# Attention and feed-forward on one core: the maximum over keys turned and spread by VectorE in 32x32 blocks

## The edit

TensorE's `turn_max` and `spread_max` are gone. VectorE transposes the 32x32 blocks of the block's maximum (the four groups of 32 partitions keep apart), reduces each run of 32 to one number, which leaves 32 partitions by 16 columns in each of the four groups, copies the four groups side by side onto the first 32 partitions, reduces over the four groups once for each destination group, and transposes a broadcast of the result, which gives every partition the maximum of each query. For even-numbered blocks the first two stages stand in the last step of the block and the last two in the first step of the next (ahead of its mask only after block 0); for odd-numbered blocks all four stand ahead of the first mask of the next block. Unit 13, the first of block 1, is folded into the maximum in its own step instead of one step later.

```diff
--- before.py
+++ after.py
@@ -96,7 +96,7 @@
         rev = sb("rev", [P, E], F32)
         minus_half = sb("minus_half", [P, TILES], F32)
         gates = sb("gates", [P, TILES], F32)
-        tile_max = sb("tile_max", [P, 4], F32)
+        tile_max = sb("tile_max", [P, W // 32], F32)
         sums = sb("sums", [P, 2], F32)
         inv_sum = sb("inv_sum", [P, 2], F32)
         stats2 = sb("stats2", [P, 2, 6], F32)
@@ -249,6 +249,8 @@
         block_max_ready = sem("block_max_ready")
         max_turned = sem("max_turned")
         tile_max_ready = sem("tile_max_ready")
+        max_gathered = sem("max_gathered")
+        max_joined = sem("max_joined")
         max_spread = sem("max_spread")
         shifted = sem("shifted")
         exp_hi_out = sem("exp_hi_out")
@@ -705,23 +707,6 @@
                                            (parts[0][:, k], parts[1][:, k]), k == 0, k == KC - 1)
                 mm.then_inc(scores_ready, 1)
 
-            def turn_max(b):
-                pe.wait_ge(block_max_ready, b + 1)
-                for i in range(4):
-
-                    at = (i if b < WIDE else i % 2 * 2 + i // 2) * P
-                    mm = pe.transpose(max_ps[:, i * P:(i + 1) * P], block_max[:, at:at + P], ident[:])
-                mm.then_inc(max_turned, 1)
-
-            def spread_max(b):
-                pe.wait_ge(tile_max_ready, b + 1)
-                at_least(pe, shifted, shifts_by_dve(UNITS * b - 1) if b else 0)
-                at_least(pe, shift_copied, b)
-                for i in range(4):
-                    t = i if b < WIDE else i % 2
-                    mm = pe.transpose(shift_ps[:, i * P:(i + 1) * P], tile_max[:, t:t + 1].to_broadcast([P, P]), ident[:])
-                mm.then_inc(max_spread, 1)
-
             def values(h):
                 c, u = divmod(h, UNITS)
                 tiles = key_tiles(h)
@@ -857,17 +842,12 @@
                 boundary = u == 0 and b % 2 == 0 and 0 < b < HALVES
                 if boundary:
                     values(s - DEPTH)
-                    turn_max(b - 1)
                 if s < ALL:
                     scores(s)
                 if s % 2 == 1 and 2 + s // 2 < UNITS:
                     prep_turn(2 + s // 2)
-                if u == 0 and b % 2 == 1 and b < HALVES:
-                    turn_max(b - 1)
                 if s == ALL + 1:
                     hidden(0, 0)
-                if u == 1 and 1 <= b <= HALVES:
-                    spread_max(b - 1)
                 if g is not None and g % 2 == 0 and u in (5, 7):
                     for t in range(2):
                         attention(g + (u == 7), t)
@@ -890,8 +870,6 @@
                     ranks(i)
                 if s >= DEPTH and not boundary:
                     values(s - DEPTH)
-                if s == ALL:
-                    turn_max(b - 1)
 
             for s in range(ALL + UNITS):
                 if s == 10:
@@ -1250,32 +1228,34 @@
                 dve.wait_ge(exp_out, h + 1)
                 lo(pT_lo[:, h % 3], slot(h), pT_hi[:, h % 3]).then_inc(dve_split, 1)
 
-            def max_steps(b, u):
+            def max_steps(b, taken):
+
 
                 def in_half(c, units):
                     return max(0, units - (1 if c % 2 == 0 else 0))
-                return sum(in_half(c, UNITS - 1) for c in range(b)) + in_half(b, u)
-
-            def keep_max(s):
+                return sum(in_half(c, UNITS - 1) for c in range(b)) + in_half(b, taken)
+
+            def keep_max(s, taken):
+
                 b, u = divmod(s, UNITS)
                 dve.wait_ge(masked, s + 1)
-                if u < 2:
-
-                    at_least(dve, tile_max_ready, b)
-                if b % 2 == 0 and u == 1:
+                if taken < 2:
+
+                    at_least(dve, max_spread, b)
+                if b % 2 == 0 and taken == 1:
                     so_far = slot(s - 1)
-                elif b % 2 == 1 and u == 0:
+                elif b % 2 == 1 and taken == 0:
                     dve.wait_ge(block_max_ready, b)
                     so_far = block_max[:]
                 else:
-                    dve.wait_ge(max_seq, max_steps(b, u))
+                    dve.wait_ge(max_seq, max_steps(b, taken))
                     so_far = max_ps[:]
                 if u == UNITS - 1:
                     at_least(dve, max_turned, b)
                     if b % 2 == 0:
                         at_least(dve, attn_freed, KC * (b - 1) if b else 0)
                     v.tensor_tensor(block_max[:], slot(s), so_far, ALU.max).then_inc(block_max_ready, 1)
-                elif b % 2 == 0 and u == 1:
+                elif b % 2 == 0 and taken == 1:
 
                     v.scalar_tensor_tensor(out=max_ps[:], in0=slot(s), scalar=LOWEST_MAX, in1=so_far,
                                            op0=ALU.max, op1=ALU.max).then_inc(max_seq, 1)
@@ -1300,12 +1280,43 @@
             query_lo(0, 1)
             statistics(5)
 
-            def maximum(b):
-                n = 4 if b < WIDE else 2
+
+
+            def turn_max(b):
+                dve.wait_ge(block_max_ready, b + 1)
+                at_least(dve, max_spread, b)
+                v.transpose(max_ps[:], block_max[:]).then_inc(max_turned, 1)
+
+            def quarter_max(b):
                 dve.wait_ge(max_turned, b + 1)
-                at_least(dve, max_spread, b)
-                v.tensor_reduce(tile_max[:, 0:n], max_ps[:].rearrange("p (t k) -> p t k", t=n), AX.X, ALU.max) \
+                v.tensor_reduce(tile_max[:], max_ps[:].rearrange("p (c k) -> p c k", k=32), AX.X, ALU.max) \
                     .then_inc(tile_max_ready, 1)
+
+            def join_max(b):
+
+                n = W // 32
+                m = n if b < WIDE else n // 2
+                dve.wait_ge(tile_max_ready, b + 1)
+                for i in range(4):
+                    v.tensor_copy(max_ps[0:32, i * n:(i + 1) * n], tile_max[i * 32:(i + 1) * 32]).then_inc(max_gathered, 1)
+                dve.wait_ge(max_gathered, 4 * b + 4)
+                for i in range(4):
+                    v.tensor_reduce(max_ps[i * 32:(i + 1) * 32, 4 * n:4 * n + m],
+                                    max_ps[0:32, 0:4 * n].rearrange("p (k c) -> p c k", c=m), AX.X, ALU.max).then_inc(max_joined, 1)
+
+            def spread_max(b):
+                n = W // 32
+                m = n if b < WIDE else n // 2
+                dve.wait_ge(max_joined, 4 * b + 4)
+                at_least(dve, shift_copied, b)
+                joined = max_ps[:, 4 * n:4 * n + m]
+                if m < n:
+                    joined = joined.unsqueeze(1).to_broadcast([P, 2, m])
+                    v.transpose(shift_ps[:].rearrange("p (i c k) -> p i c k", i=2, k=32),
+                                joined.unsqueeze(3).to_broadcast([P, 2, m, 32])).then_inc(max_spread, 1)
+                else:
+                    v.transpose(shift_ps[:].rearrange("p (c k) -> p c k", k=32),
+                                joined.unsqueeze(2).to_broadcast([P, n, 32])).then_inc(max_spread, 1)
 
             def shift(h):
                 c, u = divmod(h, UNITS)
@@ -1522,11 +1533,15 @@
                 shift_first = u == 0 and b % 2 == 0 or b == HALVES and u in (0, 2) or h == 0
                 if shift_here and shift_first:
                     shift(h)
-                if u == 0 and b % 2 == 0 and 1 <= b <= HALVES:
-                    maximum(b - 1)
+                if u == 0 and b % 2 == 0 and 0 < b < HALVES:
+                    turn_max(b - 1)
+                    quarter_max(b - 1)
+                    join_max(b - 1)
+                    spread_max(b - 1)
                 if s == UNITS:
 
-                    maximum(0)
+                    join_max(0)
+                    spread_max(0)
                 if s < ALL:
                     mask(s)
                 if u == 2 and b % 2 == 0 and 2 <= b <= WIDE:
@@ -1541,22 +1556,21 @@
                     query_lo(1, 0)
                 if s == UNITS:
                     prep_lo(1 + SHIFT_AT // 2)
-                if s == SHIFT_AT:
-                    keep_max(UNITS)
                 if s == SHIFT_AT + 1:
                     query_lo(1, 1)
                 if u == 12 and b % 2 == 1 and b < WIDE:
-                    keep_max(s)
+                    keep_max(s, u)
                     if b >= 3:
                         query_lo((b + 1) // 2, 0)
                     if 3 <= b < WIDE - 1:
                         query_lo((b + 1) // 2, 1)
-                if u == 0 and b % 2 == 1 and b > 1:
-                    maximum(b - 1)
                 if shift_here and not shift_first:
                     shift(h)
-                if s < ALL and (1 <= u < 12 or u == 0 and b % 2 == 1 and b > 1 or u == 12 and (b % 2 == 0 or b >= WIDE)):
-                    keep_max(s)
+                if u == 0 and b % 2 == 1 and b > 1:
+                    join_max(b - 1)
+                    spread_max(b - 1)
+                if s < ALL and (b % 2 == 0 and u > 0 or b % 2 == 1 and u < 12):
```

(4 more changed lines are left out.)

## The program it belongs to

```python
# x: (3327, 256) f32, adj: (3327, 3327) bool
def _L0_gnn_ref(neuron_states, adjacency, Wq, Wk, Wv):
    q = neuron_states @ Wq.T
    k = neuron_states @ Wk.T
    v = neuron_states @ Wv.T
    mask = adjacency.T
    scores = jnp.where(mask, q @ k.T, NEG)
    attn = jax.nn.softmax(scores, axis=1)
    attn = jnp.where(mask, attn, 0.0)
    return attn @ v
...
x = x + _L0_gnn_ref(_layernorm(x, axis=-1), adj, L0_gnn_Wq, L0_gnn_Wk, L0_gnn_Wv)
x = x + _L0_ffn_ref(_layernorm(x, axis=-1)[None], L0_ffn_router_w, L0_ffn_w1, L0_ffn_b1, L0_ffn_w2, L0_ffn_b2)[0]
```

## Baseline

| | |
|---|---|
| median of 3 runs | 702.79 us |
| the profiled execution | 702.72 us, span 700.9 us |
| TensorE matmul busy | 695.9 us (99%), 4083 instructions |
| VectorE busy | 499.1 us (71%), 931 instructions |
| ScalarE busy | 341.6 us (49%) |
| GpSimd busy | 337.6 us (48%) |
| granted TensorE clock | 1.0 in every stage |
| chain that ended last | TensorE 98%, VectorE 1% |

### Its profile

How to read it: one execution, slowest core, us unless ns; L and a number is a source line. 1 busy time by engine, 2 the same in 40 slices (tenths; PEclk the granted TensorE clock), 3 DMA queues, 4 the chain that set the end, 5 groups by cost and what they waited for, 6 DMA issues and landing times.

```text
span 700.9 us, 11425 instructions
## 1 busy us (share of the span) xinstructions
PE 695.9 (99%) x4083; PEld 605.8 (86%) x4083; DVE 499.1 (71%) x931; ACT 341.6 (49%) x636; POOL 337.6 (48%) x304
## 2 busy tenths in 40 slices
PE   8999999999999999999999999999999999999998
PEld 5788888888888888888888888888989999999998
DVE  5996767757677687777778777776878644574745
ACT  4666344343444344433443534434467855565552
POOL 4659493845657375662838456474675400000000
PEclk9999999999999999999999999999999999999999
DMA  8101111120211102110111201112032722222111
GB/s 273 47 16 34 53 35 31 51 74 20 64 31 61 45 22 74 34 62 30 49 47 41 84 20 60 32 64 76 16 122 90 271 91 91 77 91 76 61 46 46
DMA packets 32073, 45.70 MB, mean 65 GB/s; under 512 B 3984, under 2 KB 17040, under 8 KB 32016
## 3 DMA queue, kind: packets, MB, share of 16 engines
q1 hardware_dynamic: 32016, 44.97, 20.2%
HBM read 31.33 MB, written 13.63 MB: 64 GB/s over the span
## 4 chain that ended last, share of the span: by engine, by line
PE 98%; DVE 1%; issue 0%; ACT 0%; POOL 0%; DVEq 0%; POOLq 0%
PE score_ps L627 13%; PE score_ps L629 13%; PE score_ps L628 13%; PE attn_ps L741 10%; PE attn_ps L742 9%; PE attn_ps L746 9%; PE attn_ps L627 5%; PE attn_ps L629 5%; PE attn_ps L628 5%; PE max_ps L627 1%; PE max_ps L629 1%; PE max_ps L628 1%; PE qr_ps L780 1%; PE shift_ps L638 1%; PE qr_ps L800 1%; PE qr_ps L782 1%
## 5 line engine op out<-in xcount | busy, mean ns | idle before, releaser
L564 POOL TENSOR_TENSOR pT_lo<-ring,pT_hi 128x512 fp32r<-128x512 f32 x163 | 211.7, 1305 | 192.4 <-ACT ring L1014 192.4
L1013 ACT ACTIVATE pT_hi<-ring 128x512 fp32r<-128x512 f32 x169 | 106.2, 628 | 241.6 <-DVE ring L1314 220.3
L1201 DVE SCALAR_TENSOR_TENSOR ring<-edges_sb,score_ps 128x512 f32<-128x512 uint8 x169 | 115.7, 685 | 110.9 <-PE score_ps L629 98.7
L627 PE MATMUL score_ps<-qT_hi,xnT_hi 128*128 128x512 f32 (+1 forms) x470 | 168.1, 358 | 1.0 <-DVE ring L1201 0.5
L629 PE MATMUL score_ps<-qT_hi,xnT_lo 128*128 128x512 f32 (+1 forms) x470 | 166.2, 354 | 0.0
L628 PE MATMUL score_ps<-qT_lo,xnT_hi 128*128 128x512 f32 (+1 forms) x470 | 165.0, 351 | 0.0
L741 PE MATMUL attn_ps<-pT_hi,xn_hi 128*128 128x512 f32 (+1 forms) x310 | 118.8, 388 | 0.0
L742 PE MATMUL attn_ps<-pT_hi,xn_lo 128*128 128x512 f32 (+1 forms) x310 | 115.2, 376 | 0.0
L1014 ACT ACTIVATE ring<-ring 128x512 f32<-128x512 f32 x169 | 104.0, 616 | 0.0
L627 PEld LDWEIGHTS score_ps<-qT_hi,xnT_hi 128*128 128x128 f32 x470 | 88.3, 188 | 14.1 <-issue 1.1
L629 PEld LDWEIGHTS score_ps<-qT_hi,xnT_lo 128*128 128x128 f32 x470 | 88.3, 188 | 13.5
(11 more groups left out here) (209 smaller groups left out, 1119.4 us busy)
## 6 DMA issues: line engine op xcount, KB each, us to landing
edges_sb<-in_edges SPq DMA_DIRECT2D x26, 256.0 KB, 2.7
xhatT_out<-r_sb SPq DMA_DIRECT2D x26, 256.0 KB, 2.3
edges_sb<-in_edges SPq DMA_DIRECT2D x13, 320.0 KB, 2.9
x<-in_x SPq DMA_DIRECT2D x13, 256.0 KB, 2.8
x_out<-x SPq DMA_DIRECT2D x13, 256.0 KB, 2.0
qT_hi<-xhatT_out SPq DMA_DIRECT2D x13, 256.0 KB, 2.8
qT_lo<-xhatT_out SPq DMA_DIRECT2D x13, 256.0 KB, 3.1
ring<-x_out SPq DMA_DIRECT2D x13, 256.0 KB, 5.1
```

The source lines that it names most:

```text
L564: g.tensor_tensor(pT_lo[:, h % 3], slot(h), pT_hi[:, h % 3], ALU.subtract).then_inc(probs_split, 1)
L627: pe.matmul(out_ps, lhs[0], rhs[0], start=start, stop=False)
L1013: a.activation(pT_hi[:, h % 3], slot(h), ACT.Exp, scale=1 / TINY).then_inc(exp_hi_out, 1)
L1201: v.scalar_tensor_tensor(out=slot(s), in0=edges_here, scalar=1.0, in1=score_ps[s % 2][:], op0=ALU.subtract, op1=ALU.add).then_inc(masked, 1)
```

## Forecast, written ahead of the run

TensorE was taken to bound the kernel, busy 695.9 of 700.9 us. The sum was 702.8 - 11.4 + 0.6 + 1.2 + 0.5 = 693.7 us; the forecast was 693.5 us, range 690.8 to 697.5.

## On the chip

New time over old: 1.0061, so slower.

The changed kernel takes 706.79 us (median of 7 runs, 705.45 to 708.43) against 702.88 us before (7 runs, 702.2 to 703.38): a ratio of 1.0061, 95% interval 1.0051 to 1.0071. It is 3.9 us slower. The forecast was 693.5 us.

What follows compares the result with a forecast made beforehand.

Steps and rivals of the forecast that it cites:

- Three prices: Stalls added back in the sum: 0.6 us at six middle places, 1.2 us at first block's end, 0.5 us at last block.
- the middle: After even blocks begin, the mask ends at 79.5 instead of 78.4 us and just fits; 0.1 us allowed per place.
- the last block's end: The last block's shifts start about 1 us later on VectorE, for some 0.5 us.
- the price of the first block's end: VectorE has hardly any idle time; the mask at 41.94 moves back about 2 us, for a stall near 1.2 us.
- The new work: VectorE per block: two transposes at 0.69 us each, eight small instructions about 1 us for all; about 2.4 us more.
- The slack: At the first block's end, the mask's delay of about 2 us exceeds TensorE's slack, leaving a stall near 1.2 us.
- The removal: Four transposes of the maximum and four spreading it leave TensorE: 0.88 us in each of 13 blocks, 11.4 us.
- a 32-bit transpose: On VectorE, priced like the reduction at 0.69 us; the slower case, 2.2 us, meant about 711 us; slower had chance 0.05.
- six places: After an even block begins, the chain stands ahead of the mask; 0.1 us lateness allowed at each of six.
- this chain: Transpose, reduction, join and spread on VectorE, ahead of the mask after an even block begins: 3.1 us.
- the wrong shift: The last block's own shifts, forecast to start about 1 us later, for some 0.5 us.

## Review

### Why the prediction was wrong

**The main cause.** The first block's end turned a small gain into a loss. With VectorE's form in block 0 alone and TensorE's transposes in the other twelve, the kernel took 706.96 us against 702.89; with the same form in the other twelve and not in block 0, it took 701.69 us. VectorE has next to no idle time there, since it still prepares the inputs beside masking, and about 3.2 us of new work delayed the first mask of the second block from 41.94 to 45.17 us. TensorE waited 3.12 us for it. Its granted clock fell to 0.50, which is the 1.2 GHz level, towards the end of the wait and stayed there until shortly before 52 us.

**Three prices failed, not one.** The prediction's sum took 11.4 us off for the transposes and put back 1.2 us at the first block's end, 0.6 us in the middle and 0.5 us at the last block's end. Set side by side, and with 0.90 us of removed transposes added back for each block, the timelines of the changed kernel and of the kernel before show some 6.2, 7.0 and 2.5 us there. The sign of the result hangs on the first block's end, but the forecast of 693.5 us (the sum itself gave 693.7) would have missed without it too, as the 701.69 us show, and the middle is mis-sized by more.

**The step that failed first: the price of the first block's end.** The prediction put that mask back by "about 2 us", though its own prices add up to 2.4 us of new work, and the stall at 1.2 us. Three things were wrong in it. The new work was under-priced: the four copies took 0.76 us and the four small reductions 1.00 us, where I had 1 us for all eight, and each transpose 0.71 to 0.73. The slack was over-priced: before, the scores that need this mask started at 43.07 us and the mask ended at 42.62, and TensorE, freed of its own transposes, was ready at 42.9, so nearly all of the delay became a wait. And the clock was left out. TensorE was 2.9 us late when the wait ended and 5.7 us late at 52.05 us, so the low clock took another 2.7 us. With 13 unneeded products of ones put into the wait the clock stayed at 1.00 there, the scores after the mask started as late as before (46.20 against 46.00 us), and the kernel took 705.25 us instead of 706.79; the first product with the values came 2.0 us earlier. Some 0.7 us did not come back, as VectorE was late with the next mask too: TensorE waited another 0.33 us for it, and its lateness rose there by 0.6 us. Section "Terms" of "TensorE: Matmul & The Clock Gate" of the Trainium skill gives the cost of a throttled stretch as its time multiplied by the share of clock pulses that are held back; the trace agrees to about a tenth: from 46.00 us to shortly before 52, some 5.9 us at 0.50 make 3.0, and 2.7 was measured.

**The order was not to blame.** With that one mask moved ahead of the join and the spread the kernel took 705.59 us. The wait did not go but came one unit later, 2.98 us long, because the next mask was as late as ever. The 1.2 us gained against the changed kernel came with a shorter low clock in the profile (it fell after 48 us, not before 46). The amount of work in a full stretch counted here, not what stood in front of what.

**The removal was right.** The eight transposes were priced at 0.88 us a block, and side by side the two timelines give 0.90 at each block's end. That a 32-bit transpose runs at about the rate of a reduction (717 and 731 ns against 691) was right too.

**The middle was priced at 0.1 us a place and only at six places.** With VectorE's form in blocks 1 to 11 alone the kernel took 699.48 us, 3.1 us less than before, where 9.9 us of transposes are gone. The six places are the ends of the odd blocks, where the whole chain of transpose, reduction, copies, small reductions and transpose stands ahead of the mask. I priced this chain at 3.1 us and it took 3.9; after block 1 and block 11 TensorE waited 0.60 and 0.53 us for that mask. The ends of the even blocks had no price at all, and they lost more: the first shift of a block must wait for the spread, and exponential and low part come after it. After block 2's end VectorE's timeline of the changed kernel reads:

```profile
116.25 0.68 DVE L1257 TENSOR_TENSOR block_max<-ring,max_ps 128x512 f32<-128x512 f32 x1
...
121.34 0.73 DVE L1318 STREAM_TRANSPOSE shift_ps<-max_ps 128x512 f32<-128x512 f32 x1
...
123.37 0.68 DVE L1325 TENSOR_TENSOR ring<-ring,shift_ps 128x512 f32<-128x512 f32 x1
```

The block's maximum and the shift in the kernel before:

```profile
110.92 0.68 DVE L1277 TENSOR_TENSOR block_max<-ring,max_ps 128x512 f32<-128x512 f32 x1
...
116.28 0.68 DVE L1314 TENSOR_TENSOR ring<-ring,shift_ps 128x512 f32<-128x512 f32 x1
```

The shift comes 7.1 us after the block's maximum; before, it came 5.4 us after it. GpSimd's low part follows at 125.32 us, and TensorE waits for that:

```profile
126.65 0.50 PE L629 MATMUL attn_ps<-pT_hi,xn_hi 128*128 128x512 f32 x1 [0.75 <-POOL pT_lo L566]
```

Between the first and the last block's end the trace of the changed kernel has eight waits of over 0.15 us, 3.4 us in all: two for a mask (after blocks 1 and 11), four for this low part (after blocks 2, 4, 6 and 8) and two for GpSimd's low part of an output. TensorE's lateness rises by 4.7 us at these eight instructions and by about 0.1 us more behind most of them. Taken from the middle of one block to the middle of the next, and with the 0.90 us of removed transposes added back, it rises by 2.8 us at the six priced ends and by 4.2 us at the five unpriced ones, 7.0 us in all. The steps beyond the waits are small and stay unexplained one by one.

**The last block was priced at 0.5 us, and for the wrong shift.** With block 12 given back to TensorE as well the time fell from 701.69 to 699.48 us. Of these 2.2 us the profiles show 1.5 us at the last block's end and 0.8 us in the feed-forward, where the two kernels are the same. I had thought of the last block's own shifts. The long wait, 1.65 us in the changed kernel, was for the low part of the last unit of block 11: the transpose and the reduction of block 12's maximum now stand ahead of that unit's shift. VectorE's timeline, changed kernel:

```profile
522.96 0.68 DVE L1257 TENSOR_TENSOR block_max<-ring,max_ps 128x512 f32<-128x512 f32 x1
...
523.89 0.71 DVE L1288 STREAM_TRANSPOSE max_ps<-block_max 128x512 f32<-128x512 f32 x1
524.64 0.69 DVE L1292 TENSOR_REDUCE tile_max<-max_ps 128x16 f32<-128x512 f32 x1
525.25 0.68 DVE L1325 TENSOR_TENSOR ring<-ring,shift_ps 128x512 f32<-128x512 f32 x1
```

and the kernel before:

```profile
520.43 0.68 DVE L1277 TENSOR_TENSOR block_max<-ring,max_ps 128x512 f32<-128x512 f32 x1
...
521.37 0.68 DVE L1314 TENSOR_TENSOR ring<-ring,shift_ps 128x512 f32<-128x512 f32 x1
```

This shift comes 2.3 us after the block's maximum where it came 0.9 us after it. Block 12's own first shift is late as well, but TensorE waits only 0.17 us for what follows from it. Putting block 11's last shift back ahead of the two instructions was not tried.

**What stays open.** The parts measured alone, +4.1 us for block 0 and -1.2 us for the rest, sum to +2.9, and the whole change lost 3.9. In the profiles the difference lies in the length of the low clock: after waits of 3.11 and 3.12 us, the first product with the values was 4.63 us late with VectorE's form in block 0 alone, where the clock was back before 50 us, and 5.67 us late in the changed kernel, where it was back just before 52 us. The changed kernel's runs with a mean clock of 0.993 took 707.35 to 708.43 us, those with 0.998 took 705.45 to 706.74. What makes the low stretch longer in one execution than in another is not shown. Nor was the other change at the first block's end tried by itself, that the first unit of block 1 is folded into the maximum one step earlier; it is in both kernels that lost 4 us and not in those with TensorE's transposes in block 0. That fold starts at 46.38 us, behind the late mask, so it has no part in the wait of 3.12 us, but it stands ahead of the mask after it.

### What to carry to other kernels

Moving work from the full engine to one that is 71% busy is priced by the idle time in the stretch where it lands, not by the average: look at the timeline of the receiving engine at each place, the start and the end of the kernel first. A stall of TensorE of about 3 us had a second price here, as its clock fell with it; ask for the clock in every stretch that follows a wait. Where a change repeats in stages, keep it in the stages that have room: the same edit in 11 of 13 blocks gave 3.1 us, in all 13 it lost 3.9. At each place, follow every instruction that the new work stands ahead of, not only the one that comes to mind first.

### What the runs showed of the hardware

VectorE's transpose of 128x512 32-bit elements into PSUM took 717 ns from SBUF and 731 ns from a broadcast input in PSUM, against 691 ns for the reduction. The Trainium skill, "VectorE: DVE Perf Modes", section "The three transpose paths", says that it turns 32x32 blocks each by itself and not a full 128x128; this is what the eight small instructions (four copies, four reductions of 32 partitions each) make up for here, 1.76 us a block, more than the two transposes together (1.45 us).

The low clock after a wait of about 3.1 us began at different times: in the changed kernel's profile it fell before 46 us, while TensorE still waited, and was back just before 52 us; with block 0 alone it fell after 46 us, when TensorE already worked again, and was back before 50 us. After a wait of 1.78 us at the last block's end it fell in one profiled execution (the kernel with the products of ones, 0.50 from 528 to 530 us) and not in another (all but block 0 on VectorE, 1.00 throughout).
